# A language-model tower on one Trainium2 core: sequences embedded inside the global steps, weight splits re-placed in GpSimd's order

## The chip, the cores and the metric

The kernel runs on one core of one Trainium2 chip. The metric is the device time of one execution in microseconds (us); lower is better. The engines are TensorE (PE; PEld is its weight load), VectorE (DVE), ScalarE (ACT), GpSimd (POOL) and SyncE (SP), which here only issues transfers.

## What is computed

Eight sequences of 256 tokens are embedded, sent through one global attention, and then through six layers of windowed attention and a gated feed-forward part; the attention output of the global part is added again at the end. Cut to what matters, with V = 50257, D = 256, 16 heads of 64:

```python
h  = jnp.take(tok_weight * ((mask_u < 0.9) / 0.9), x, axis=0)      # (8, 256, 256)
h  = h + global_attention(layernorm(h), W_Q, W_K, W_V, W_O)        # causal, rotary
y  = layernorm(h)
for layer in range(6):
    y = y + local_attention(shift_tokens(y), Wqkv[layer], Wo[layer])   # window 64
    y = y + (a * gelu(gate)) @ W2[layer]     # a, gate = split(layernorm(y) @ W1[layer] + b1)
out = h + y
```

All of it is float32. TensorE multiplies each projection in three parts: the rounded weight `Wh` and the rest `Wl` (weight minus rounded weight) with the rounded input `xsh`, and `Wh` with the input's rest `xsl`. So each layer's weights have to be split once: ScalarE copies the raw weight to the rounded one, then GpSimd subtracts to get the rest.

## The kernel before

Everything stays in on-chip memory: the residual streams `hT` and `xT` of all eight sequences, and one set of weights at a time. The program of each engine is written out by hand as a list of calls in a fixed order; semaphores tie them together. One call of `body` is a step. A step works on up to four sequences at once: it projects queries, keys and values of sequence q, does the attention of sequence a (the one before), the normalisation and the first half of the feed-forward part of f, and the second half of d. There are 8 global steps (the first one, and the first step of layer 0, are mixed), 48 layer steps and 3 closing steps. `bodies` lists them; steps that differ only in the sequence's number are a loop (`Fori`).

Ahead of the first step stands the embedding of all eight sequences. GpSimd issues 32 indirect gathers (weight rows into `qr`, dropout rows into `gu`); VectorE masks, takes the mean off (`embed_centred`), works out the reciprocal root of the variance in 11 small Newton instructions and scales (`embed_normalised`); TensorE turns each tile and ScalarE keeps it in `hT` and `xT`. Only then does ScalarE round the six pieces of the global weights, and GpSimd takes their rests. At the very end, behind the last step, `restore` adds the kept `h` to each sequence, TensorE turns it, ScalarE copies it out and SyncE stores it, for all eight in turn.

What a step does on GpSimd: the reciprocal root of the feed-forward part's variance (`root`, for `ln_spread` on TensorE), eight `add_turned` (the second half of the rotary turn; VectorE's `rotate` makes its two inputs and waits for the add two slots back, since `t2` has two buffers), and in the layers two `norms` and eight `scale_qk`. TensorE's `turn_qk` of the next step waits for these. Between them stand the splits:

- `cut_qkv`, six pieces of each weight set. Pieces 0 to 2 of the next layer are cut in the step of sequence 7, pieces 3 to 5 in the step of sequence 0 of the layer itself.
- `cut_wo`, two halves at once, in the step of sequence 1.
- `cut_w1`, four pieces at once, at the end of the step of sequence 1.

`project(c)` waits for the piece it needs (`g_wl`), `out_project` for both halves of `Wol` (`g_wol`), `up(0)` for all of `W1l` (`g_w1l`). `gate_biases` (VectorE, semaphore `v_bG`) comes right behind `add_ffn`, early in a step; `scale_p(b, u)` scales the attention's probabilities of unit u of four and raises `v_p` by two (three in the global steps).

The global step's lines that matter on VectorE, in their order:

```python
                take_rest(b)
                add_global(b)
                evac_k(b, 0)
                maxima(b, 0)
...
                scale_p(b, 1)
                evac_o(b, 0)
                rotate(b, 3)
                norms(b, 0)
                maxima(b, 2)
                evac_q(b, 3)
```

## Time and profile before

| | before |
|---|---|
| median of 3 runs | 3335.09 us (3334.76 to 3335.28) |
| profiled execution, own time | 3334.14 us |
| its span in the profile | 3332.3 us |
| TensorE busy (matmul / weight load) | 95% / 82% |
| VectorE, ScalarE, GpSimd busy | 81%, 69%, 54% |
| granted TensorE clock, mean | 0.994 of full |

The busy shares are means over the whole run. GpSimd's and VectorE's spans include time in which an instruction had started and did not get on. A matmul's span includes the pipeline's depth, so a busy TensorE is not one at its peak. Line numbers (L1605) are those of the kernel before.

### The profile page before, as it was taken

How to read it: one execution, taken by the hardware profiler on the slowest of the kernel's cores; microseconds unless marked ns; L12 is line 12 of the kernel's file. 1: busy time of each engine (PE TensorE's matmuls, PEld its weight loads, DVE VectorE, ACT ScalarE, POOL GpSimd, SP SyncE). 2: the span in 40 equal slices, each digit the busy share in tenths (PEclk: the TensorE clock that was granted, in tenths of full speed). 3: DMA queues.
4: the chain of work that ended last, by engine and by line, in shares of the span. 5: the costliest groups of instructions: out<-in, count | busy, mean ns of one | idle time of the engine just before them, and what ended most of it. 6: DMA issues, size and time to landing. Idle time of an engine off the chain costs nothing.

```text
span 3332.3 us, 86878 instructions
## 1 busy us (share of the span) xinstructions
PE 3150.5 (95%) x28720; PEld 2747.1 (82%) x28720; DVE 2701.5 (81%) x7976; ACT 2306.7 (69%) x6773; POOL 1808.6 (54%) x1101
## 2 busy tenths in 40 slices
PE   3899998899999999999999999999999999999997
PEld 2777776788888888888888888888888888888886
DVE  6787888888888888878888888888887888888874
ACT  3566666767677777777676767777776768776764
POOL 5321125755567564667555675646675556755550
PEclk9999999999999999999999999999999999999998
DMA  4000011000010000100000100001000001000001
GB/s 117 5 5 4 6 35 48 2 1 0 0 43 32 10 0 0 33 25 28 1 0 7 38 31 10 0 0 33 25 28 1 0 7 37 32 9 0 0 0 51
DMA packets 45098, 58.79 MB, mean 18 GB/s; under 512 B 15632, under 2 KB 32012, under 8 KB 44696
## 3 DMA queue, kind: packets, MB, share of 16 engines
q1 hardware_dynamic: 43288, 51.11, 5.0%
q0 software_dynamic: 1536, 4.20, 0.5%
q8 instruction: 151, 2.47, 0.3%
q14 instruction: 123, 1.01, 0.1%
HBM read 51.10 MB, written 4.19 MB: 17 GB/s over the span
## 4 chain that ended last, share of the span: by engine, by line
PE 70%; DVE 13%; issue 8%; ACT 7%; DMA 0%; POOL 0%; DVEq 0%; ACTq 0%; POOLq 0%; SPq 0%
PE A L477 8%; PE A L479 7%; PE A L478 7%; PE A L651 7%; PE T L497 5%; PE S L524 4%; PE O L569 4%; PE T L549 4%; PE S L592 3%; PE S L594 3%; PE S L595 3%; PE S L639 2%; DVE Pr L1256 2%; PE O L574 2%; DVE t L1278 2%
## 5 line engine op out<-in xcount | busy, mean ns | idle before, releaser
L1576 POOL TENSOR_TENSOR qr<-qr,t 128x512 f32<-128x512 f32 x448 | 585.0, 1306 | 1063.3 <-DVE t L1278 1063.3
L917 ACT ACTIVATE Pr<-Pr,nm 128x128 f32<-128x128 f32 x1536 | 594.4, 389 | 228.4 <-DVE nm L1217 228.2
L477 PE MATMUL A<-Wh,xsh 128*128 128x512 f32 x1344 | 570.2, 424 | 10.7 <-DVE xT L1373 9.6
L479 PE MATMUL A<-Wh,xsl 128*128 128x512 f32 x1344 | 532.5, 396 | 0.0
L478 PE MATMUL A<-Wl,xsh 128*128 128x512 f32 x1344 | 532.4, 396 | 0.0
L1585 POOL TENSOR_TENSOR rn<-ssq,minus_half 128x32 f32<-128x32 f32 x96 | 520.8, 5425 | 0.0
L1597 POOL TENSOR_TENSOR qr<-qr,rn 128x512 f32<-128x512 f32 x384 | 446.0, 1191 | 7.5
L1256 DVE TENSOR_TENSOR Pr<-Pr,rr 128x512 f32<-128x512 f32 x448 | 434.1, 1009 | 7.7
L1217 DVE CUSTOM_DVE_ANT_0 Pr<-S,mk 128x128 f32<-128x128 f32 x1792 | 402.2, 284 | 21.0 <-issue 20.7
L1274 DVE TENSOR_TENSOR qr<-raw,tab 128x512 f32<-128x512 f32 x448 | 378.7, 845 | 9.3 <-ACT raw L850 9.3
L1278 DVE TENSOR_TENSOR t<-raw,tab 128x512 f32<-128x512 f32 x448 | 361.5, 807 | 0.0
L927 ACT ACTIVATE PT<-T 128x512 f32<-128x512 f32 x448 | 246.5, 598 | 158.2 <-PE T L549 156.8
L849 ACT ACTIVATE sq<-A 128x512 f32<-128x512 f32 x384 | 226.0, 588 | 150.2 <-PE A L479 143.2
L477 PEld LDWEIGHTS A<-Wh,xsh 128*128 128x128 f32 x1344 | 253.9, 189 | 73.6 <-issue 17.3
L569 PE MATMUL O<-PT,V 128*64 128x128 f32 x1792 | 283.7, 295 | 22.9 <-ACT PT L927 16.3
L479 PEld LDWEIGHTS A<-Wh,xsl 128*128 128x128 f32 x1344 | 253.8, 189 | 60.4
L850 ACT ACTIVATE raw<-A 128x512 f32<-128x512 f32 x448 | 262.8, 588 | 49.0 <-PE A L479 38.0
L478 PEld LDWEIGHTS A<-Wl,xsh 128*128 128x128 f32 x1344 | 254.5, 189 | 42.9
L917 ACT ACTIVATION_READ_ACCUMULATOR Pr<-Pr,nm 128x1 f32 x1536 | 288.5, 188 | 0.0
L1269 DVE TENSOR_REDUCE ssq<-sq 128x8 f32<-128x512 f32 x384 | 260.2, 678 | 24.2 <-ACT raw L850 23.1
L549 PE MATMUL T<-idf,Pr 128*128 128x128 f32 x1792 | 240.7, 275 | 29.5 <-DVE Pr L1256 17.5
L651 PE MATMUL A<-G,W 128*128 128x256 f32 x1152 | 264.3, 379 | 0.7 <-DVE G L1334 0.7
(157 smaller groups left out, 8329.8 us busy)
## 6 DMA issues: line engine op xcount, KB each, us to landing
Wraw<-in_l_wqkv SPq DMA_DIRECT2D x72, 256.0 KB, 3.0
W1raw<-in_l_w SPq DMA_DIRECT2D x6, 1408.0 KB, 6.0
Wo<-in_l_wo SPq DMA_DIRECT2D x6, 1024.0 KB, 5.6
W<-in_l_w SPq DMA_DIRECT2D x6, 640.0 KB
kept<-hT SPq DMA_DIRECT2D x8, 256.0 KB, 2.5
qr<-kept SPq DMA_DIRECT2D x1, 2048.0 KB, 7.8
tab<-in_tab_l SPq DMA_DIRECT2D x6, 256.0 KB, 3.2
Wraw<-in_wq SPq DMA_DIRECT2D x4, 256.0 KB, 6.0
```

The lines of the kernel that those rows point to most:

```text
L477: mm(ps[:, :], xsh[:, k, toks], Wh[:, k, kind, cols], start=(k == 0 and b.q.kind == "L"), stop=False)
L478: mm(ps[:, :], xsh[:, k, toks], Wl[:, k, kind, cols], start=False, stop=False)
L479: last = mm(ps[:, :], xsl[:, k, toks], Wh[:, k, kind, cols], start=False, stop=(k == KD - 1))
L569: mm(to[:, 0:P], V[:, 0, cols], p[:, 0, :], start=True, stop=True)
L651: last = mm(A[1][:, o * SEQ:(o + 1) * SEQ], W2[:, m, o * P:(o + 1) * P], G[:, m, :], start=(m == 0), stop=(m == MT - 1))
L917: last = f(x, x, ACT.Exp, bias=nm[:, u % 2, i:i + 1], scale=-1.0, accum_out=rs[:, u % 2, i:i + 1])
L1217: return v.tensor_tensor_reduce(to, of, mask, -1.0, 3e38, ALU.add, ALU.min, least_to)
L1256: v.tensor_tensor(x, x, r[:, :, a, :, None].to_broadcast((P, 2, TT, P)), ALU.mult).then_inc(v_p, 1)
L1278: v.tensor_tensor(t2[:, slot % 2, :].rearrange("p (h x d) -> p h x d", x=2, d=32), r.rearrange("p (h x d) -> p h x d", x=2, d=32)[:, :, :: ...
L1576: p.tensor_tensor(chunk(slot), chunk(slot), t2[:, slot % 2, :], ALU.add).then_inc(g_add, 1)
L1585: p.tensor_tensor(rn[:, half, :], ssq[:, half, :], minus_half[:, 0:1].to_broadcast((P, 4 * 8)), ALU.pow).then_inc(g_rn, 1)
L1597: p.tensor_tensor(x, x, rn[:, half, i * 8:(i + 1) * 8, None].to_broadcast((P, 8, DH)), ALU.mult).then_inc(g_rot, 1)
```

## The change

The embedding ahead of the steps is left with sequence 0. Sequence s + 1 is embedded inside global step s: gathers on GpSimd into two small buffers `gwb` and `gub` (in the first step between splits and adds; otherwise behind the adds, one step ahead), `embed_centred`, `embed_variance` and `embed_normalised` among VectorE's work, the power on GpSimd (`embed_root`) in place of the Newton instructions, turns on TensorE, squares and copies on ScalarE. Seven of the eight `restore` go into the second-last step. The global weights' first four pieces are cut beside sequence 0's embedding, the last two in the first step.

In the layers GpSimd's splits get other places, each behind a wait for VectorE (`v_bG`: the copy of the gate biases; `v_p`: the scaling of probabilities), and the ones that stood together are parted: `cut_wo` into two places, `cut_w1` into two larger pieces (now by columns, `W1CUTS`) moved to the step of sequence 2, where the first stands ahead of `root`. ScalarE's rounding of the pieces moves up accordingly. TensorE waits for each half of `Wol` and `W1l` by itself, and `project(3)` of the global step goes ahead of `turn_ps(0)`. VectorE's `variance` of the global step goes ahead of `scale_p(0)`. The loop over global steps 3 to 6 is written out.

```diff
+W1CUTS = (slice(FULL, W1N), slice(0, FULL))
...
             def body(b):                                  # GpSimd
                 later = next_cuts(b)
                 start = b.q is not None and isinstance(b.q.seq, int) and b.q.seq == 0
+                wo = b.a is not None and isinstance(b.a.seq, int) and b.a.seq == 0
+                third = b.q is not None and b.q.kind == "L" and isinstance(b.q.seq, int) and b.q.seq == 2
+                if third or (start and b.a and b.a.kind == "L"):
+                    pool.wait_ge(v_bG, b.n_f + 1)
+                if third:
+                    cut_w1(b, 0)
+                if start and b.a and b.a.kind == "L":
+                    cut_qkv(*later[0])
                 if b.f:
                     root(b)
                 if b.q:
-                    for slot in range(3):
-                        add_turned(b, slot)
-                if b.a and isinstance(b.a.seq, int) and b.a.seq == 0:
-                    cut_wo(b)
+                    add_turned(b, 0)
+                    add_turned(b, 1)
+                if start and b.a is None:
+                    cut_qkv(*later[4])
+                if b.q:
+                    add_turned(b, 2)
+                if third or wo or (later and b.a and not (start and b.a.kind == "G")):
+                    pool.wait_ge(v_p, part(b, 1, 3 if b.a.kind == "G" else 2))
+                if third:
+                    cut_w1(b, 1)
+                if wo:
+                    cut_wo(b, 0)
+                if later and b.a and not (start and b.a.kind == "G"):
+                    cut_qkv(*later[1 if start else 0])
                 if b.q:
                     add_turned(b, 3)
+                if start and b.a is None:
+                    cut_qkv(*later[5])
+                if b.a is None and embeds(b):
+                    gather(b.q.seq + 1)
...
                 if b.q:
                     norms(b, 0)
                     scale_qk(b, (0, 1, 2, 3))
-                if later and not start:
-                    cut_qkv(*later[0])
+                if wo:
+                    cut_wo(b, 1)
+                if later and b.a and not (start and b.a.kind == "G"):
+                    cut_qkv(*later[2 if start else 1])
+                if b.a and embeds(b):
+                    embed_root(b.q.seq + 1)
                 if b.q:
                     add_turned(b, 4)
...
                 if b.q:
                     add_turned(b, 5)
-                if later and not start:
-                    cut_qkv(*later[1])
+                if later and not start and b.a.kind == "L":
+                    pool.wait_ge(v_p, part(b, 3, 2))
+                    cut_qkv(*later[2])
+                if b.a is None and embeds(b):
+                    embed_root(b.q.seq + 1)
                 if b.q:
                     add_turned(b, 6)
                     add_turned(b, 7)
+                if embeds(b) and b.q.seq + 2 < SEQS:
+                    gather(b.q.seq + 2)
+                if b.q:
                     norms(b, 1)
                     scale_qk(b, (4, 5, 6, 7))
-                if later and not start:
+                if later and not start and b.a.kind == "G":
                     cut_qkv(*later[2])
-                if second:
-                    cut_w1(b)
...
-            for s in range(SEQS):
-                pool.wait_ge(gathered[s % 2], 64 * (s // 2))
-                for t in range(s * TT, (s + 1) * TT):
...
+            gather(0)
+            cut_qkv(0, 0)
             pool.wait_ge(zeroed, 5)
+            embed_root(0)
+            pool.wait_ge(v_xs, 1)
+            for i in range(1, 4):
+                cut_qkv(0, i)
             bodies(pool, body)
...
             def gather(s):
+                pool.wait_ge(pe_e, s)
+                pool.wait_ge(pe_n, s)
+                for t in range(TT):
+                    i = s * TT + t
+                    for table, to in ((emb_w, gwb), (emb_u, gub)):
+                        p.indirect_dma_start(out=to[:, t, :], ...).then_inc(gathered, 16)
...
             def global_step(b):                           # VectorE
                 take_rest(b)
                 add_global(b)
                 evac_k(b, 0)
+                if embeds(b) and b.f:
+                    embed_centred(b.q.seq + 1)
                 maxima(b, 0)
...
                 rotate(b, 2)
+                if embeds(b):
+                    embed_variance(b.q.seq + 1)
                 scale_p(b, 1)
                 evac_o(b, 0)
                 rotate(b, 3)
                 norms(b, 0)
                 maxima(b, 2)
+                if embeds(b):
+                    embed_normalised(b.q.seq + 1)
                 evac_q(b, 3)
...
             def global_step(b):                           # TensorE
                 scores(b, 1)
+                project(b, 3)
                 turn_ps(b, 0)
-                project(b, 3)
...
                 values(b, 2)
+                if embeds(b):
+                    embed(b.q.seq + 1)
+                    turn_norm(b.q.seq + 1)
                 project(b, 8)
...
             # end of ScalarE's, TensorE's and VectorE's programs
-            pairs(act, restore)
+            restore(SEQS - 1)
```

## Rows read from the trace of the kernel before

**Rows 1.** Stretches from one step's `xsh` copy to the next; busy us (instructions) by engine.

```profile
96.77:158.70 61.93, 52.77 (x458) 43.22 (x456) 46.61 (x162) 38.06 (x132) 16.81 (x11) 0.94 0.01 1
332.24:390.31 58.07, 53.56 (x484) 45.03 (x483) 45.15 (x169) 36.92 (x130) 11.26 (x9) 1.00 0.01 5
...
1305.32:1361.14 55.82, 55.54 (x518) 49.15 (x517) 46.28 (x135) 40.02 (x119) 31.09 (x20) 1.00 0.00 0
1361.14:1420.65 59.51, 56.43 (x518) 49.08 (x517) 49.48 (x134) 42.86 (x122) 36.99 (x22) 1.00 0.19 57
1420.65:1479.14 58.49, 56.95 (x518) 49.25 (x517) 49.36 (x141) 42.94 (x122) 39.60 (x24) 1.00 0.02 6
1479.14:1538.38 59.24, 57.36 (x525) 50.55 (x524) 47.78 (x135) 44.28 (x122) 39.59 (x23) 1.00 0.13 44
1538.38:1594.49 56.11, 54.14 (x511) 47.85 (x510) 47.27 (x134) 40.02 (x118) 37.07 (x23) 1.00 0.05 14
```

**Rows 2.** Timeline, ScalarE: the `xsh` copies that open two steps, 36 steps apart.

```profile
906.30 0.71 ACT L864 ACTIVATE xsh<-xT 128x256 fp32r<-128x256 f32 x2
...
2963.36 0.71 ACT L864 ACTIVATE xsh<-xT 128x256 fp32r x2
```

**Rows 3.** Timeline of the start: start us, length us, engine, line, operation [idle before <- releaser].

```profile
11.82 0.47 DVE L1521 TENSOR_SCALAR gu<-gu 128x512 f32<-128x512 f32 x1 [2.95 <-DMA gu<-in_emb_u,idx]
...
12.87 3.38 SPq L410 DMA_DIRECT2D Wraw<-in_wv  x2
...
70.00 2.27 DVE L1165 TENSOR_TENSOR xsl<-xT,xsh 128x512 fp32r<-128x512 f32 x1 [7.32 <-ACT xsh L857]
...
72.52 0.77 PE L475 MATMUL A<-bias,pick 128*128 128x512 f32 x1 [9.48 <-DVE xsl L1165]
...
87.13 1.66 POOL L1576 TENSOR_TENSOR qr<-qr,t 128x512 f32<-128x512 f32 x1 [0.63 <-DVE t L1278]
```

**Rows 4.** Transfers issued in the first 80 us: median us from issue to landing.

```profile
gu<-in_emb_u,idx POOLq DMA_INDIRECT x16, 4.9
```

**Rows 5.** Groups of instructions by line and shape: count | busy us, mean ns | idle before.

```profile
L1605 POOL TENSOR_TENSOR Wl<-Wraw,Wh 128x1024 fp32r<-128x1024 f32 x42 | 105.3, 2517 | 20.6 <-ACT Wh L872 20.6
...
L1671 POOL DMA_INDIRECT gu<-in_emb_u,idx x16 | 15.6, 975 | 4.9 <-issue 4.9
...
L1112 ACT ACTIVATE sqF<-xf 128x256 f32<-128x256 f32 x8 | 3.3, 408 | 12.3 <-PE T L793 12.3
...
L1537 DVE TENSOR_TENSOR xf<-xf,ry 128x512 f32<-128x512 f32 x4 | 2.8, 692 | 0.1
```

**Rows 6.** Timeline of a step of sequence 1: VectorE's scaling, GpSimd's `cut_wo`, TensorE.

```profile
1500.82 4.56 DVE L1256 TENSOR_TENSOR Pr<-Pr,rr 128x512 f32<-128x512 f32 x2
...
1501.99 5.61 POOL L1613 TENSOR_TENSOR Wol<-Wo,Woh 128x1024 fp32r<-128x1024 f32 x2
...
1506.03 0.65 PE L549 MATMUL T<-idf,Pr 128*128 128x128 f32 x4 [1.60 <-DVE kT L1207]
```

**Rows 7.** Timeline of an undisturbed layer step: gate biases, root, `ln_spread`.

```profile
1259.12 0.16 DVE L1158 TENSOR_SCALAR bG<-par 128x6 f32 x1
...
1259.94 0.70 POOL L1568 TENSOR_TENSOR ry<-rt,minus_half 128x2 f32<-128x2 f32 x1 [5.36 <-DVE rt L1301]
...
1263.28 0.38 PE L621 MATMUL O<-idf,ry 128*128 128x128 f32 x2
```

**Rows 8.** Timeline of a global step: VectorE ahead of `maxima(0)`; eight turns on TensorE.

```profile
337.89 0.06 DVE L1214 MEMSET gate<- 128x1 f32 x1 [2.78 <-PE S L524]
...
349.86 1.03 PE L497 MATMUL T<-idf,qr 128*128 128x128 f32 x8
```

**Rows 9.** Timeline of the end: VectorE in the second-last step; first and last store.

```profile
3289.82 0.76 DVE L1296 TENSOR_TENSOR xf<-xT,O 128x256 f32<-128x256 f32 x2 [2.77 <-PE O L605]
...
3319.32 0.39 SPq L441 DMA_DIRECT2D out<-sqF  x1
...
3329.74 0.37 SPq L441 DMA_DIRECT2D out<-t  x1
```

More of the change, by code:

```diff
@@ L316, in bodies @@
             g(2, 1, 0)
-            with eng.Fori(3, SEQS - 1) as s:
+            for s in range(3, SEQS):
                 g(s, s - 1, s - 2)
-            g(SEQS - 1, SEQS - 2, SEQS - 3)
             l(0, 0, "G")
@@ L344, in residual, with embeds, closing @@
             return xT[:, k, ds(s, 1), 1 - k:SEQ + 1 - k]
+        def embeds(b):
+            return b.q is not None and b.q.kind == "G" and b.q.seq < SEQS - 1
+        def closing(b):
+            return b.q is None and b.a is None and b.f is not None
         def next_cuts(b):
@@ L662, in body @@
                     held["T0"] = held["T1"] = [(a_pt, part(b, 0, 0))]
+                if b.q and (b.a is None or b.a.kind == "G"):
+                    n = b.n_q + 1 if b.q.kind == "G" else SEQS
+                    turned = held["T0"] if b.a else []
+                    held["T0"], held["T1"] = turned + [(a_e, n)], turned + [(a_n, n)]
                 if b.a is None or b.a.kind == "L":
@@ L984, in global_step @@
                 evac_chunk(b, 2)
+                if start:
+                    cut_qkv(*later[1])
                 cut_wo(b)
@@ L998, in global_step @@
                 evac_o(b, 1)
-                if start:
-                    cut_qkv(*later[2])
                 evac_chunk(b, 6)
@@ L1020, in local_step @@
                 second = b.q is not None and b.q.kind == "L" and isinstance(b.q.seq, int) and b.q.seq == 1
-                if b.a is None and start:
-                    for x in later:
-                        cut_qkv(*x)
                 if b.a:
@@ L1027, in local_step @@
                     take_input(b)
+                if b.a is None and start:
+                    for x in later[4:]:
+                        cut_qkv(*x)
                 if start and b.a:
@@ L1043, in local_step @@
                     evac_p(b, 0)
+                if start and b.a:
+                    cut_qkv(*later[1])
+                if b.a:
                     exps(b, 1)
@@ L1048, in local_step @@
                     warm_table(b, 0, ACT.Gelu)
+                if closing(b):
+                    for s in range(4):
+                        restore(s)
                 if b.q:
                     evac_chunk(b, 4)
+                if later and not start:
+                    cut_qkv(*later[0])
                 if b.a:
@@ L1064, in local_step @@
                 if later and not start:
-                    cut_qkv(*later[0])
+                    cut_qkv(*later[1])
                 if b.a:
                     exps(b, 2)
-                if start and b.a:
-                    cut_qkv(*later[2])
                 if b.q:
@@ L1436, in local_step @@
                     evac_k(b, 1)
+                if closing(b):
+                    for s in range(4):
+                        restore(s)
                 if b.f:
@@ L1559, in _ @@
-            pairs(dve, restore)
+            embed_centred(0)
+            embed_variance(0)
+            embed_normalised(0)
+            bodies(dve, body)
+            restore(SEQS - 1)
         @block.gpsimd
@@ L1626, in body @@
                 start = b.q is not None and isinstance(b.q.seq, int) and b.q.seq == 0
-                second = b.q is not None and b.q.kind == "L" and isinstance(b.q.seq, int) and b.q.seq == 1
-                if start and b.a is None:
-                    for x in later:
-                        cut_qkv(*x)
+                wo = b.a is not None and isinstance(b.a.seq, int) and b.a.seq == 0
[3 more added lines that the diff above has]
+                if third:
+                    cut_w1(b, 0)
+                if start and b.a and b.a.kind == "L":
+                    cut_qkv(*later[0])
                 if b.f:
@@ L1645, in body @@
                     scale_qk(b, (0, 1, 2, 3))
[L1646 to L1647 removed]
+                if wo:
[4 more added lines that the diff above has]
+                    embed_root(b.q.seq + 1)
                 if b.q:
                     add_turned(b, 4)
[L1650 removed]
+                if start and b.a and b.a.kind == "G":
                     cut_qkv(*later[2])
```

324 lines of the change are left out of this document (167 added, 157 removed).

## The prediction

> **What bounds the kernel now.** I read first the busy time by stretch, cut at each step's `xsh` copy. An undisturbed layer step takes 55.82 us with TensorE busy 55.54 of them, so nothing off TensorE can shorten it; VectorE has 9.5 us free in it and GpSimd 24.7 us [rows 1]. Time is to be had only where steps are longer than that, and ahead of and behind the steps. Second, the timeline of the start: TensorE's first projection stands at 72.52 us, behind the embedding of eight sequences and the splits of the global weights [rows 3]. Third, the four steps around a layer boundary (sequences 7, 0, 1, 2): 59.51, 58.49, 59.24 and 56.11 us, together 10.1 us over four undisturbed ones [rows 1]. Between the two copies of rows 2 lie 36 steps and five boundaries: 2057.06 us less 36 x 55.82 = 47.5 us, so 9.5 us for each boundary [rows 1, 2]. Fourth, the end: the stores of eight sequences go out one behind the other from 3319.32 to 3329.74 us [rows 9].
>
> What these stalls are shows beside `cut_wo`. Its two subtractions run on GpSimd from 1501.99 us for 5.61 us; VectorE's two scalings, begun at 1500.82, take 4.56 us for work of 2 x 0.69 us (an instruction of that size in the start takes 0.69), and TensorE waits 1.60 us for what follows on VectorE [rows 5, 6]. So a float32 subtraction on GpSimd and a two-input instruction on VectorE hold each other up; a split costs about its length on VectorE when VectorE has such work, and nothing when VectorE waits or has work of another kind.
>
> **The change part by part,** against the profiled execution's own 3334.1 us.
>
> *Start up to the first projection.* Sequence 0's gathers have landed at 11.82 us [rows 3]. Then: centring, one instruction of 0.47 and three of 0.69, 2.6; squares 2 x 0.41 and two accumulator reads of some 0.2, 1.2; power 0.7 [rows 7]; scaling 0.7; four turns in a cold TensorE about 1.1; copies to `xT` and `xsh` and the rest `xsl`, about 2; semaphore steps 1: 21 us. ScalarE has, ahead of the copy to `xT`, the rounding of four weight pieces; the fourth pair is issued from 12.87 to 16.25 us [rows 3], and if it lands as late as the gathers did (4.9 us, [rows 4]) it is there at 21 and the first projection at 24 to 25. Fewer gathers compete with it now, so 24 is what I take; ends 21 and 27. Gain 48.5.
>
> *First step.* Before, the next step's copy came 24.3 us behind the first projection (72.52 to 96.77, [rows 1, 3]). Now five splits instead of three follow that projection, and the gather of sequence 1 stands behind them. Before, the fourth add ended at 88.8, 16.3 us behind the first projection [rows 3]; plus two splits of 2.5, 21.3; plus four gather issues of (15.6 + 4.9) / 16 = 1.28, 26.4 [rows 5]; landing some 2.5 later, 29; centring 2.6, squares 1.2, variance and power 0.9, 33.7; the last two rotations with GpSimd's adds between them 2.8, scaling 0.7, turns and copy 1.4: 38.6. Behind the waiting centring on VectorE stand rotations 6 and 7, and behind `embed_root` the adds 6 and 7, but TensorE needs only the embedded sequence. So the step is 14.3 longer (ends 8, if the landing hides behind the rotations, and 20). Start and first step together: -34 (ends -26 and -43).
>
> *Embedding in steps 1 to 6.* TensorE gets eight turns, 1.03 us when warm [rows 8]. Centring falls into 2.78 us in which VectorE waits ahead of `maxima(0)` [rows 8]; if sequence data were late there, it would cost all its 2.6. Variance and scaling (0.2 + 0.7) and ScalarE's squares (1.2) stand in the middle, where TensorE waits for VectorE already (58.07 us, 53.56 busy, [rows 1]); I count half of these 2.1 us. Together 2.1 a step (ends 1.0, the turns alone, and 5.0, everything in the open): +12.6 (6 to 30). `gather(s + 2)`, behind the adds, makes `norms` wait, which does nothing in a global step. Step 1 also had `cut_wo` in one go: it is 3.9 us longer than its neighbours [rows 1], of which parting should give 3 back (ends 0 and 4).
>
> Here the Trainium skill speaks against the change. In "SBUF — State Buffer", section "SBUF: two separate sides", it says that gathers issued by GpSimd need it to write their descriptors, and that it is locked out while VectorE runs a copy in its two-port mode. No row here shows such a hold-up; by that rule four gathers, each held by one copy of up to 0.7 us, would add 2.8 us to the first step and nothing elsewhere, since the others are issued a step ahead. The same section calls the port pair that GpSimd and VectorE share an exclusive lock for the length of an instruction; on two-input work the trace agrees [rows 6].
>
> *Steps into layer 0.* The splits in layer 0's first step keep their places. `cut_wo` parted and `cut_w1` moved: -3 (ends -8 and +2).
>
> *The five layer boundaries.* Total GpSimd work is the same. Sequence 7's step (3.7 us over): split 0 moves behind the scaling of unit 1, where VectorE's next work is largely evacuation and reduction; split 2 moves from the very end, where it delayed the next step's turns, to the scaling of unit 3. I expect 1.0 left. Sequence 0 (2.7 over): the first split starts behind the gate biases at (in step time) 1259.28, takes 2.5, and `root` behind it ends at 1262.5, still ahead of `ln_spread` at 1263.28 [rows 5, 7]; VectorE's first rotation is held 0.9. 1.5 left. Sequence 1 (3.4 over, of which 1.6 is ScalarE's rounding of W1 ahead of the next copy): 0.7 left. Sequence 2 (0.3 over): it gets the W1 split ahead of `root`. 1536 columns at 2.5 us per 1024 are 3.8 us [rows 5], so `root` ends at 1263.8 and `ln_spread` is 0.8 late; the rotation behind is held 2.4 us, and what TensorE waits for next, the normalised input of `up(0)` and the scaling of unit 1, is late by about 2. 2.3 left. Sum 5.5 against 9.5: -4 a boundary, -20 in all. Ends: 0 (the new holds cost what the old ones did) and -40 (nearly all hidden).
>
> *The end.* Four restores fit into VectorE's 2.77 us of waiting in the second-last step [rows 9], three more while it waits for `up`; TensorE and ScalarE wait there too. What follows the last `add_ffn` is one sequence, so the last store goes out where the first did: 3329.74 - 3319.32 = -10.4. Ends -12 and -7 (restores hold up `up`).
>
> Sum: -34 + 12.6 - 3 - 3 - 20 - 10.4 = -57.8; 3334.1 - 57.8 = 3276.3. The median lies 1.0 above the profiled time, so 3277 us.
>
> **The rivals.** *The boundaries do not gain* (the old holds return in the steps of sequences 0 and 2): for it, total GpSimd work stays and the W1 split now stands ahead of `root`; against it, GpSimd has 24.7 us free in a step and the long pairs are parted [rows 1, 6]. 3277 + 20 = 3297 us. *The embedding lies in the open* in steps 1 to 6, with each step 5 us longer: VectorE is what TensorE waits for there; against it the 2.78 us gap [rows 8]. 3277 + 17 = 3294 us. *The boundaries gain nearly all:* 3277 - 20 = 3257 us. *Slower than before:* each wait ties GpSimd to VectorE, and its splits then stand unhidden. Per boundary these are six pieces of 2.5, `cut_wo` of 5.6 and W1 with 2816 columns, 6.9: 27.5 us [rows 5, 6]. All in the open: 18 more than the 9.5 now, 5 x 18 = +90, 3297 + 90 = 3387 us. It decides (no gain left) from 9.5 + (3335 - 3297) / 5 = 17 us lost a boundary. Against it: waits end early in the step and only GpSimd's slack is used. *The skill's rule on gathers:* by the trace's instruction lengths 4 x 0.7 us, 3280 us, which lies in the forecast's range.
>
> **How the numbers follow.** Forecast 0.55 (gather rule included, 0.06 of it), boundaries without gain 0.15, embedding in the open 0.11, nearly all gained 0.15, slower 0.03, start undone by late weights or gathers with about no change 0.01. The likeliest case's own range is 3266 to 3290. The range over all, with the ends of the start (-8 to +9) added: 3254 to 3300 us. A measurement of this kernel tells 0.2% (6.7 us) from nothing. Faster 0.96, within 0.2% 0.01, slower 0.03.
>
> **What would show it.** First projection at 24 us and the next step's `xsh` copy near 62; global steps 2 to 6 near 60.2 us; undisturbed layer steps still 55.8; the four steps around a boundary 228.8 instead of 233.4, with the loss now in sequence 2's step and `ln_spread` waiting for the root; two scalings beside `cut_wo` no longer over 4 us; the last `add_ffn` followed by one restore. The prediction is wrong if the first step is over 45 us, if the steps of sequences 0 and 2 are longer than 59 us, or if the undisturbed steps change.

## The result, and the profile after

The changed kernel takes 3301.91 us (median of 4 runs, 3299.43 to 3302.22) against 3335.19 us for the kernel before (4 runs beside them, 3334.76 to 3336.54): ratio 0.9897, 95% interval 0.9885 to 0.9909. It is faster by 33 us where 58 were forecast, and 1.9 us above the forecast's range. The profiled execution took 3299.43 us; its span is 3297.6 us, 34.7 less than the 3332.3 of before.

The steps after, from `xsh` copy to `xsh` copy: the first step, steps 1, 4 and 7, an undisturbed layer step, then the four steps around the boundary from layer 1 to 2 (they answer to [rows 1]; columns as there: length, busy us (instructions) of PE, PEld, DVE, ACT, POOL, then the granted clock, the DMA share and GB/s).

```profile
20.34:63.43 43.09, 26.19 (x96) 19.82 (x96) 25.75 (x23) 11.47 (x21) 30.07 (x19) 0.88 0.22 62
63.43:129.55 66.12, 56.06 (x468) 46.24 (x467) 48.22 (x168) 39.78 (x136) 23.27 (x19) 0.92 0.05 16
246.85:305.51 58.66, 54.55 (x492) 45.95 (x491) 47.45 (x175) 38.43 (x137) 15.65 (x14) 1.00 0.05 15
422.81:485.67 62.86, 55.31 (x484) 46.59 (x483) 48.85 (x169) 39.49 (x134) 18.11 (x12) 0.97 0.15 47
1282.71:1338.51 55.80, 55.52 (x518) 49.13 (x517) 46.50 (x135) 39.98 (x118) 31.05 (x20) 1.00 0.00 0
1338.51:1398.04 59.53, 56.29 (x518) 49.03 (x517) 49.07 (x134) 42.59 (x121) 38.63 (x23) 1.00 0.19 58
1398.04:1458.17 60.13, 56.54 (x518) 49.25 (x517) 51.55 (x141) 42.71 (x122) 38.17 (x23) 1.00 0.01 4
1458.17:1515.25 57.08, 55.80 (x518) 49.07 (x517) 47.14 (x135) 44.16 (x123) 35.98 (x22) 1.00 0.14 46
1515.25:1572.92 57.67, 56.43 (x518) 49.36 (x517) 48.14 (x135) 40.07 (x119) 37.89 (x22) 1.00 0.05 14
```

And the two copies that answer to [rows 2], 36 steps apart:

```profile
883.26 0.71 ACT L914 ACTIVATE xsh<-xT 128x256 fp32r<-128x256 f32 x2
...
2941.30 0.71 ACT L914 ACTIVATE xsh<-xT 128x256 fp32r x2
```

Cut at the same copies, both spans add up in full (the layer stretch "five boundaries" holds 36 steps; what it has over 36 x 55.82 is the boundaries' loss):

| stretch | before | after | measured | forecast |
|---|---|---|---|---|
| start and first step | 96.77 | 63.43 | -33.3 | -34 |
| global step 1 | 61.93 | 66.12 | +4.2 | +2.1 - 3 |
| global steps 2 to 6 | 289.67 | 293.25 | +3.6 | +10.5 |
| global step 7 | 57.91 | 62.86 | +5.0 | 0 |
| first seven steps of layer 0 | 400.02 | 397.60 | -2.4 | -3 |
| five boundaries | 2057.06 | 2058.03 | +1.0 | -20 |
| four undisturbed steps of layer 5 | 223.25 | 223.25 | 0 | 0 |
| last step with a projection, to the end | 145.73 | 133.09 | -12.6 | -10.4 |
| sum | 3332.3 | 3297.6 | -34.7 | -57.8 |

Of the forecast's 57.8 us, 23 are missing. The boundaries account for 21 and steps 1 and 7 for another 10, of which the embedding and the end, both cheaper than forecast, gave 9 back.

*Start.* Timeline after (start us, length us, engine, line, operation):

```profile
11.53 0.43 DVE L1416 TENSOR_SCALAR gub<-gub 128x512 f32<-128x512 f32 x1 [2.37 <-DMA gub<-in_emb_u,idx]
...
21.95 0.77 PE L481 MATMUL A<-bias,pick 128*128 128x512 f32 x1 [2.81 <-DVE xsl L1201]
...
47.67 0.95 POOL L1626 DMA_INDIRECT gub<-in_emb_u,idx  x1 [0.30 <-issue]
...
50.41 1.01 DVE L1416 TENSOR_SCALAR gub<-gub 128x512 f32<-128x512 f32 x1 [5.84 <-DMA gub<-in_emb_u,idx]
...
54.81 0.73 POOL L1633 TENSOR_TENSOR ery<-evar,minus_half 128x2 f32<-128x2 f32 x1 [3.69 <-DVE evar L1429]
...
55.07 0.80 PE L481 MATMUL A<-bias,pick 128*128 128x512 f32 x1 [11.94 <-ACT V L874]
```

The first projection stands at 21.95 us. From there the chain runs as worked out: gathers issued 26.7 us behind it (26.4 forecast), the mask at 28.5 (29), the root ends at 33.6 (33.7). Only the tail is longer: TensorE idles 11.94 us until ScalarE's evacuation `V` at 54.44, which stands behind `embed_squares` on ScalarE.

*Step 7.* Timeline of the two splits behind the scaling of unit 1, then the granted clock behind TensorE's wait (columns as in the first fence of this section):

```profile
450.26 2.39 POOL L1674 TENSOR_TENSOR Wl<-Wraw,Wh 128x1024 fp32r<-128x1024 f32 x1 [1.83 <-DVE PrX L1295]
450.71 2.50 DVE L1310 TENSOR_TENSOR qr<-raw,tab 128x512 f32<-128x512 f32 x1
...
455.12 2.41 DVE L1270 TENSOR_TENSOR nm<-nm,nx 128x2 f32<-128x2 f32 x1
455.12 2.39 POOL L1674 TENSOR_TENSOR Wl<-Wraw,Wh 128x1024 fp32r<-128x1024 f32 x1
458.83 0.16 DVE L1270 TENSOR_TENSOR nm<-nm,nx 128x2 f32<-128x2 f32 x1
...
461.17 2.03 PE L538 MATMUL S<-kT,qz 128*128 128x128 f32 x8 [4.06 <-DVE kT L1243]
...
461.17:466.17 5.00, 4.78 (x48) 4.14 (x48) 4.55 (x14) 2.41 (x7) 0.41 (x1) 0.66 0.00 0
```

The first split holds `rotate(3)` 2.50 us instead of 0.68. The second begins in the same 10 ns as a minimum over 128x2 elements and holds it 2.41 us; its twin at 458.83 takes 0.16. TensorE waits 4.06 us for the `kT` copy behind them, and the 5 us that follow have a granted clock of 0.66: part of them runs at 1.2 instead of 2.4 GHz. Step 1 shows the same with `cut_wo`: holds of 2.48 and 2.39 us, then a wait of 3.08 us. But step 1 also has a wait that its neighbours have not, ahead of its first split:

```profile
87.13 1.13 PE L538 MATMUL S<-kT,qz 128*128 128x128 f32 x8 [2.00 <-DVE kT L1243]
```

In the steps that embed later, TensorE waits 0.76 us at this place. They have `embed_centred` ahead of `maxima(0)`, where VectorE waits anyway; step 1 has no sequence in its feed-forward part, and there the kernel puts `embed_centred` behind `scale_p(0)`, between VectorE's urgent work. That this makes the wait is read from the trace; no run moves it.

*Boundary, sequences 7, 0 and 2.* The same timeline:

```profile
1396.78 0.98 PE L503 MATMUL T<-idf,qr 128*128 128x128 f32 x7 [1.76 <-issue]
...
1408.41 2.47 POOL L1674 TENSOR_TENSOR Wl<-Wraw,Wh 128x1024 fp32r<-128x1024 f32 x1 [5.15 <-DVE bG L1194]
1408.55 2.56 DVE L1219 TENSOR_TENSOR tab<-tab,qks 128x64 f32<-128x64 f32 x2
1410.84 0.70 POOL L1637 TENSOR_TENSOR ry<-rt,minus_half 128x2 f32<-128x2 f32 x1
1411.24 0.35 DVE L1219 TENSOR_TENSOR tab<-tab,qks 128x64 f32<-128x64 f32 x2
...
1416.89 0.43 PE L575 MATMUL O<-PT,V 128*64 128x128 f32 x2 [1.87 <-DVE xf L1342]
...
1525.16 3.50 POOL L1686 TENSOR_TENSOR W1l<-W1raw,W1h 128x1536 fp32r<-128x1536 f32 x1 [4.50 <-DVE bG L1194]
...
1529.82 0.43 PE L629 MATMUL O<-idf,ry 128*128 128x128 f32 x2 [0.65 <-POOL ry L1637]
```

In sequence 0's step the split behind `v_bG` holds the rotary tables that VectorE builds only in this step (`tab`, 2.56 us instead of 0.35 for the same pair later); rotations and normalisation are late by that, and TensorE waits 1.87 us. In sequence 7's step TensorE stands idle for 1.76 us ahead of the turns, for nothing that the profile shows ("issue"); in the trace of before the same stall is there, at 1419.38, with 1.45 us. In sequence 2's step `ln_spread` waits 0.65 us for the root behind the W1 split.

*End.* One restore is left behind the last `add_ffn`; the only store there goes out at 3295.10 us and answers to the eight of [rows 9]:

```profile
3295.10 0.37 SPq L447 DMA_DIRECT2D out<-t  x1
```

### The profile page after: what moved, and what is told of

Same layout as the page of the kernel before. It is cut to its first block and busy times, and to the rows that moved or that the text cites. A ratio compares the mean times of both kernels' runs of the same rounds, so it can differ in the third digit from the quotient of the medians.

```text
span 3297.6 us, 86141 instructions
## 1 busy us (share of the span) xinstructions
PE 3141.8 (95%) x28720; PEld 2741.5 (83%) x28720; DVE 2688.4 (82%) x7888; ACT 2301.3 (70%) x6773; POOL 1796.7 (54%) x1097
## 3 DMA queue, kind: packets, MB, share of 16 engines
q0 software_dynamic: 1536, 4.20, 0.4%
## 5 line engine op out<-in xcount | busy, mean ns | idle before, releaser
L1310 DVE TENSOR_TENSOR qr<-raw,tab 128x512 f32<-128x512 f32 x448 | 430.2, 960 | 18.8 <-ACT raw L880 18.8
L1292 DVE TENSOR_TENSOR Pr<-Pr,rr 128x512 f32<-128x512 f32 x448 | 392.9, 917 | 7.7
L600 PE MATMUL S<-OTh,Woh 128*128 128x256 f32 x896 | 258.7, 289 | 12.4 <-DVE G L1370 10.8
```

The lines of the kernel that those rows point to most:

```text
L1292: v.tensor_tensor(x, x, r[:, :, a, :, None].to_broadcast((P, 2, TT, P)), ALU.mult).then_inc(v_p, 1)
L1310: v.tensor_tensor(qr[:, t, kind, half * HALF:(half + 1) * HALF].rearrange("p (h d) -> p h d", d=DH), r.rearrange("p (h d) -> p h d", d=DH) ...
```

## The experiments

Edits are against the changed kernel unless another is named. Ratios are to the kernel before on the same chip; a run without a ratio is a single execution, and step lengths come from its trace. "Boundary loss" is the 36-step stretch less 36 x 55.82, over five: 9.51 us before, 9.70 after.

**1. The splits of steps 1 and 7 without the wait and one place later: the first behind add 3, the second behind add 5.**

```diff
-                if third or wo or (later and b.a and not (start and b.a.kind == "G")):
-                    pool.wait_ge(v_p, part(b, 1, 3 if b.a.kind == "G" else 2))
+                in_global = b.a is not None and b.a.kind == "G"
+                if not in_global and (third or wo or (later and b.a)):
+                    pool.wait_ge(v_p, part(b, 1, 2))
...
                 if wo:
-                    cut_wo(b, 1)
+                    cut_wo(b, 0 if in_global else 1)
...
+                if wo and in_global:
+                    cut_wo(b, 1)            # behind add_turned(5)
+                if later and not start and in_global:
+                    cut_qkv(*later[1])
```

> In global steps 1 and 7 alone the splits go one place back: without the wait for the scaling, the first behind add 3, the second behind add 5 (in step 7 the third at the end, as in the kernel before). Theory A, GpSimd's two splits close together hold VectorE's rotation 3 and the small minimum in maxima(2), so the keys of unit 3 are late (TensorE waits 4.06 us there in step 7, 3.08 us in step 1): step 7 falls from 62.9 to 58 us, step 1 from 66.1 to 62 or less, total some 9 us less, all other steps unchanged. Rival B, the added waits come from the embedding's work on VectorE or ScalarE: step 7, which embeds nothing, would show nothing of it, and step 1 stays at 66. Rival C, ScalarE's earlier rounding is what is late: both stay.

3295.37 us. The two steps, columns as before:

```profile
63.55:124.80 61.25, 53.30 (x468) 43.81 (x467) 48.30 (x168) 39.82 (x137) 23.05 (x19) 0.97 0.05 15
418.10:476.10 58.00, 53.72 (x484) 45.10 (x483) 47.39 (x169) 39.40 (x134) 19.07 (x12) 1.00 0.17 51
```

Step 1 went from 66.12 to 61.25 and step 7 from 62.86 to 58.00, and TensorE's busy time with them: 9.7 us, waits and slow clock together. For step 7 theory A holds; for step 1 experiment 7 has more to say. The span fell by only 4.0 (3297.6 to 3293.6): the boundary stretch was 3.6 us longer, since sequence 0's steps in layers 2 and 4 took 61.27 and 61.50 us, and layer 0 was 1.8 us longer. Those two steps stand behind a stall of TensorE without a releaser, after which the granted clock was 0.66 for 5 us. Behind the stall of 1.92 us ahead of layer 3 the clock stayed at 1.00, and sequence 0's step took 59.82 us:

```profile
1389.31 1.72 PE L503 MATMUL T<-idf,qr 128*128 128x128 f32 x8 [2.01 <-issue]
...
1389.31:1394.31 5.00, 5.00 (x20) 4.40 (x21) 2.45 (x3) 2.15 (x4) 4.92 (x4) 0.66 0.33 107
```

**2. TensorE's `project(3)` back behind `turn_ps(0)` in the global steps.**

```diff
-                project(b, 3)
                 turn_ps(b, 0)
+                project(b, 3)
```

> TensorE's project(3) of the global steps goes back behind turn_ps(0). I had counted 2.1 us a step for the embedding; steps 3 to 6 became only 0.6 us longer. Theory A, the new order hides 1 us or more of the wait for VectorE's scaling and so paid for part of the embedding: steps 2 to 6 rise from 58.65 to 59.5 or more. Rival, the embedding's work simply lay in gaps and the order does nothing: they stay at 58.65.

Steps 2 to 6 took 293.11 us instead of 293.25: the order is worth nothing, and the embedding's eight turns (+1.0 us of TensorE busy) simply lie mostly in waits that were there. The theory fell. The run's time, 3295.58 us, is 3.9 us under the changed kernel's profiled execution, 1.9 of them in step 7 (60.97 us). That the edit has no part in those is not shown, but step 7 varies without it as well: 61.41 and 63.52 us in experiments 3 and 4, which leave the global steps as they are.

**3. Sequence 0's three splits back in their old places.**

```diff
-                if third or (start and b.a and b.a.kind == "L"):
-                    pool.wait_ge(v_bG, b.n_f + 1)
                 if third:
+                    pool.wait_ge(v_bG, b.n_f + 1)
                     cut_w1(b, 0)
-                if start and b.a and b.a.kind == "L":
-                    cut_qkv(*later[0])
...
-                if start and b.a and b.a.kind == "G":
+                if start and b.a:
                     cut_qkv(*later[0])
                     cut_qkv(*later[1])
```

> In the layers' steps of sequence 0 alone GpSimd's three splits go back to their places of the kernel before (two behind add 3, one behind add 4, no waits); ScalarE keeps its new order. Theory A, the first split ahead of the root holds the small table instructions and rotations that stand before normalise, by one split's length: the step of sequence 0 falls from 59.8 to 60.1 us to the 58.5 of before, five times 1.3 to 1.6 us, and TensorE's wait of 1.87 us for the normalised input is gone. Rival, ScalarE's earlier rounding makes the step longer: it stays near 60.

3294.66 us, boundary loss 9.01. Sequence 0's steps of layers 1, 4 and 5 fell to 58.26, 58.22 and 57.67 (from 59.82, 59.80, 58.61); those of layers 2 and 3 stayed at 59.93 and 59.70. All of layers 2, 3 and 4 follow a jump back of the layer loop with a stall of TensorE; behind the stalls ahead of layers 2 and 3 (2.11 and 1.91 us) the granted clock was 0.66 for 5 us, behind that ahead of layer 4 (2.12 us) it was 1.00. So the old places win 1.6 us where the clock does not hide it.

**4. The same splits and places, without the wait for the gate biases.**

```diff
-                if third or (start and b.a and b.a.kind == "L"):
-                    pool.wait_ge(v_bG, b.n_f + 1)
```

> The wait for the gate biases' copy ahead of the first split is left out in the steps of sequence 0 and 2 of each layer, the order stays. GpSimd is free about 4 us before that copy, and VectorE has evacuations there, then the scaling of unit 0. Theory A1, a split holds whatever two-input work of VectorE it meets: it meets scaling 0 instead of tables and rotations, the root comes earlier, and steps of sequence 0 and 2 are shorter by 1 to 2 us each (60.0 to 58.5, 57.7 to 56.5). Theory A2, the wait earns its place: scaling 0 is held, its turn on TensorE is late, and both steps get longer by 1 us or more.

3290.51 us, boundary loss 7.35. Steps of sequences 0 and 2:

```profile
1397.26:1455.14 57.88, 56.30 (x518) 49.16 (x517) 49.56 (x141) 42.71 (x122) 37.88 (x23) 1.00 0.01 4
...
1512.24:1568.89 56.65, 55.69 (x518) 49.22 (x517) 46.30 (x135) 40.11 (x119) 37.78 (x22) 1.00 0.05 14
```

60.13 became 57.88 and 57.67 became 56.65. What costs is the wait, which puts the split beside the tables and makes the root behind it late. 11.8 us come back over the five boundaries; the span fell by 8.9, since the start, step 7 and the end came out 1.0, 0.7 and 1.6 us longer, which this edit does not touch.

**5. The waits for the scaling taken out.**

```diff
-                if third or wo or (later and b.a and not (start and b.a.kind == "G")):
-                    pool.wait_ge(v_p, part(b, 1, 3 if b.a.kind == "G" else 2))
...
-                    pool.wait_ge(v_p, part(b, 3, 2))
```

> The waits for the scaling (units 1 and 3) are left out in all steps, the order stays. Theory A: splits then start as soon as the add before them is done and lie on the scaling itself, as cut_wo did in the kernel before; steps of sequence 1 go from 57.1 towards 58.5, of sequence 7 from 59.5 to 60.5 or more, of sequence 0 and 2 by 1 us up; total 10 to 20 us more. Rival, the waits are without effect since the adds before them end late anyway: every step within 0.3 us of now.

3341.44 us: 40 more than the changed kernel and more than the kernel before, twice what was expected; boundary loss 17.40. From sequence 2's step:

```profile
1556.53 5.09 DVE L1292 TENSOR_TENSOR Pr<-Pr,rr 128x512 f32<-128x512 f32 x2
...
1557.70 3.36 POOL L1686 TENSOR_TENSOR W1l<-W1raw,W1h 128x1280 fp32r<-128x1280 f32 x1
...
1562.28 0.44 PE L555 MATMUL T<-idf,Pr 128*128 128x128 f32 x2 [2.27 <-DVE kT L1243]
```

Without the wait the split falls onto the scaling, two-input work with TensorE right behind it: 5.09 us for work of 2 x 0.69 [rows 5]. In the new places of the layers' splits these waits are needed. In the global steps they are not: step 1 took 63.03 us without them (66.12 with), step 7 62.04 (62.86).

**6. All layer splits back in their old places, everything else kept** (first GpSimd alone, then ScalarE's rounding too).

```diff
+                second = b.q is not None and b.q.kind == "L" and isinstance(b.q.seq, int) and b.q.seq == 1
...
+                    cut_wo(b, 0)            # both halves behind add_turned(2)
+                    cut_wo(b, 1)
...
+                if second:                  # at the end of sequence 1's step
+                    cut_w1(b, 0)
+                    cut_w1(b, 1)
```

> All of GpSimd's splits in the global and layer steps go back to their places and groups of the kernel before, without the added waits (the first step's stay; the two pieces of W1 are cut one behind the other at the end of the step of sequence 1); embedding, end and ScalarE's order stay those of the changed kernel. Theory A, the re-placing of the splits earned about nothing in all, and everything gained is the start, the first step and the end: span within 5 us of 3297.6, steps of sequence 1 back at 58.5 or more, step 7 back at 58. Rival, the waits are what makes the changed kernel fast (without the scaling waits it took 3339 us): span above 3315 us. The steps of a boundary should sum to about the 233.4 us of before.

> As splits_back, and ScalarE's rounding of the weight pieces in the layer steps goes back to its old places too. What is left of the change is the embedding in the global steps, the start and the end. The difference of the changed kernel to this one is then what the whole re-placing is worth. Theory A, the re-placing earned about nothing in the layers and lost 5 us in step 7: the four steps of a boundary take the 233.4 us of before again (splits_back took 237.3, since ScalarE's copies were early and GpSimd's splits late), step 7 is at 58.0, span about 3293 us, 4 to 5 us less than the changed kernel. Rival, the grouping in the old places is dear by itself: boundaries stay at 237 and the span at 3312.

3315.53 us (ratio 0.9942, 0.9925 to 0.9958) and 3313.64 us (0.9932, 0.9915 to 0.9948), boundary loss 13.19 and 13.04. Both came out 12 to 14 us above the changed kernel, where about 3293 had been expected of the second. That looked like a gain from the re-placing. But the second's steps of sequences 7, 0 and 1 were those of the kernel before (59.45, 58.41, 59.22), and all the loss lay in sequence 2's:

```profile
1061.81 6.76 POOL L1685 TENSOR_TENSOR W1l<-W1raw,W1h 128x1536 fp32r<-128x1536 f32 x2
...
1064.66 4.46 DVE L1291 TENSOR_TENSOR Pr<-Pr,rr 128x512 f32<-128x512 f32 x2
...
1069.95 0.79 PE L483 MATMUL A<-Wh,xsh 128*128 128x512 f32 x1 [3.03 <-DVE xT L1408]
...
1069.95:1074.95 5.00, 5.00 (x12) 3.93 (x13) 2.80 (x7) 1.08 (x2) 1.96 (x2) 0.50 0.00 0
...
1518.70:1578.78 60.08, 56.77 (x511) 49.80 (x510) 47.61 (x134) 40.01 (x118) 36.59 (x21) 0.94 0.04 13
```

This version still subtracts W1 in two instructions of 1536 and 1280 columns, the kernel before in four of 704. VectorE's scalings are held 4.46 us (3.11 us before), TensorE waits 3.03 us (1.69 us before) and then runs 5 us at a granted clock of 0.50, which is 1.2 GHz.

**7. Version 6 with the W1 subtraction in four instructions.**

```diff
-                p.tensor_tensor(W1l[:, :, W1CUTS[i]], ...).then_inc(g_w1l, 1)
+                for k in range(KD):
+                    last = p.tensor_tensor(W1l[:, k, W1CUTS[i]], ...)
+                last.then_inc(g_w1l, 1)
```

> The changed kernel with the layers' splits all back in their old places (as in the run with ScalarE's order back too), but GpSimd's subtraction of W1 in four instructions (768, 768, 640, 640 columns) instead of two of 1536 and 1280; the places, the order and the bytes are the same. Theory A: what made the sequence-2 step 60.08 us there, against 56.11 in the kernel before, is the length of the hold on VectorE. TensorE waited 3.03 us at 1069.95 and then ran at half its clock for some 5 us, where the kernel before waited 1.69 us and stayed at full clock. Then the wait comes back below 2 us, the sequence-2 steps to 56 to 57 us, and the kernel to 3313.6 - 5 x 3.7 = 3295 us; the re-placing of the splits as a whole would then have been worth less than nothing. Rival: it is the cut by columns, or ScalarE's order; then the steps stay at 60 us and the kernel at 3313 us.

3302.34 us (ratio 0.9899, 0.9882 to 0.9915), boundary loss 10.04; sequence 2's steps took 56.0 to 56.3 us in four of the five boundaries and 57.79 in one. The first three lines are from that one, where the granted clock fell to 0.66 behind a wait of 1.82 us; in the other layers of the loop the same wait, 1.82 or 1.83 us, left it at 1.00:

```profile
1061.34 7.50 POOL L1686 TENSOR_TENSOR W1l<-W1raw,W1h 128x768 fp32r<-128x768 f32 x4
...
1064.19 3.25 DVE L1291 TENSOR_TENSOR Pr<-Pr,rr 128x512 f32<-128x512 f32 x2
...
1068.28 0.50 PE L483 MATMUL A<-Wh,xsh 128*128 128x512 f32 x1 [1.82 <-DVE xT L1408]
...
1516.86:1573.11 56.25, 54.15 (x511) 47.86 (x510) 47.12 (x134) 39.99 (x118) 37.13 (x23) 1.00 0.05 14
```

The four take longer in sum (7.50 against 6.76 us) and yet cost 11 us less. This settles the disputed step: with every split in its old place the kernel takes 3302.3 us, with the new places 3301.9. The re-placing as a whole was worth nothing, and the rival "the boundaries do not gain" is shown. By stretches of the two traces the new places give 1.7 us over the five boundaries (0.3 each) and 2.7 us in layer 0, and take 4.9 us in step 7 and 0.8 in step 1; the start and the end were 2.0 and 1.6 us longer in this version, which the places do not explain.

Step 1 is the surprise. With `cut_wo` in one go in its old place it is no shorter than with the new ones:

```profile
65.47:130.83 65.36, 54.08 (x468) 44.77 (x467) 48.17 (x168) 39.80 (x136) 23.69 (x19) 0.95 0.06 16
...
91.98 5.24 DVE L1291 TENSOR_TENSOR Pr<-Pr,rr 128x512 f32<-128x512 f32 x2
```

TensorE waits 2.01 us behind `embed_centred`, then 3.19 and 2.09 us for these two scalings. So of the 4.2 us that step 1 grew, 3.4 are there with `cut_wo` in its old place, beside the embedding; the new place added 0.8, hardly more than the step varies (65.26 to 66.12 us over the runs that keep the new place, 65.01 to 65.36 over those with the old one). Experiment 1's places make the step 4.1 us shorter than the old one.

**8. Experiments 1 and 4 together; then with the layer loop written out as well; then, with the loop written out, `gather(s + 1)` of the first step ahead of the last two splits; then, without that, the four W1 instructions.**

```diff
-            with eng.Fori(1, DEPTH - 1) as layer:
+            for layer in range(1, DEPTH - 1):
```

> The later places in global steps 1 and 7 and the missing gate-bias wait together. The steps are apart from each other, so the gains should add: step 1 61.2, step 7 58.0, steps of sequence 0 near 57.9 to 58.7, of sequence 2 at 56.7. Span 3297.6 - 9.7 - 8 = about 3280 us, 1.6% under the kernel before. If the two hinder each other, a step would lie off its value in the single runs.

> As the one before, with the loop over layers 1 to 4 written out on every engine. The stall of 1.5 to 2 us of TensorE at the end of sequence 7's step stands only where the layer loop jumps back (three times), not in layers 0 and 4. Theory A, it is the jump to far-off instructions: sequence 7's steps in layers 1 to 3 fall from 59.6 to 57.6 and the scatter of the steps behind them (57.9 to 61.3 us over runs) goes; some 6 us less in all. Rival, it is a wait for GpSimd's late splits: no difference, or more time, since four times the code has to be fetched.

> The unrolled kernel with the gather of sequence 1 one place up: behind add 1, ahead of the last two splits of the first step. Theory A, the first step is as long as the chain from that gather (last issue at 48.6 us, landed 50.4, centring, squares, root, two rotations, scaling): two splits of 2.8 us and two adds come out of it, the first step falls from 43.5 by 4 to 8 us. Rival, GpSimd's total work in the step sets it, since 5 us of issues then stand ahead of the splits that projections 8 to 11 wait for: within 1 us of 43.5.

> The version with the global splits behind the step's last scaling, no wait for the gate biases and the layers written out (3268.6 us), with GpSimd's subtraction of W1 in four instructions instead of two. Theory A: VectorE's normalised input for the next projection is held less, the 0.79 us that TensorE waits there in sequence 2's steps is halved; 5 x 0.4 = 2 us, 3266.5 us. Rival: the two pieces lie in slack or the extra instructions cost as much as they save; 3268.6 us, within 1.

| version | us | ratio (95%) | boundary loss |
|---|---|---|---|
| 1 and 4 | 3282.77 | 0.9839 (0.9822 to 0.9855) | 7.47 |
| + loop written out | 3268.63 | 0.9797 (0.9781 to 0.9814) | 4.84 |
| + earlier gather | 3268.52 | 0.9795 (0.9779 to 0.9811) | 4.83 |
| loop written out, W1 in four | 3269.32 | 0.9802 (0.9786 to 0.9819) | 4.95 |

The steps of sequences 7, 0, 1 and 2 with the loop written out:

```profile
1325.53:1382.67 57.14, 55.86 (x518) 49.04 (x517) 48.51 (x135) 42.60 (x121) 36.85 (x23) 1.00 0.16 53
1382.67:1440.53 57.86, 56.00 (x518) 49.13 (x517) 48.89 (x141) 42.76 (x122) 40.19 (x23) 1.00 0.04 11
1440.53:1496.79 56.26, 55.83 (x518) 49.05 (x517) 46.18 (x135) 44.18 (x123) 35.91 (x22) 1.00 0.13 46
1496.79:1553.63 56.84, 55.76 (x518) 49.29 (x517) 47.14 (x135) 40.04 (x118) 37.52 (x22) 1.00 0.04 14
```

Writing the loop out took sequence 7's step from 59.5 to 57.15 where a jump had followed it, and brought sequence 0's to 57.8 or 57.9 in all layers. It also shortened sequence 1's by 0.8 us in every layer of the loop, layer 1 included, which follows no jump: so it changes more than the jump. This is the best version, faster than both kernels. The earlier gather changed nothing: the first step took 43.40 us against 43.86. Nor did four W1 instructions: where the split stands now TensorE waits under 1 us either way (0.8 and 0.95), at full clock.

**9. The kernel before with its layer loop written out** (same diff).

> The kernel before with nothing but the layer loop written out. Theory A, the stall at the end of sequence 7's step is the jump back, whatever the splits: steps of sequence 7 in layers 1 to 3 fall from 59.5 to 57.5 or so, and sequence 0's stop scattering; 6 to 10 us less in all. Rival, it was tied to the new order of the splits: under 2 us.

3324.42 us, ratio 0.9964 (0.9952 to 0.9977), boundary loss 7.23. Sequence 7's and 0's steps:

```profile
1360.62:1418.00 57.38, 56.20 (x518) 49.10 (x517) 49.23 (x135) 42.81 (x121) 34.80 (x22) 1.00 0.17 53
1418.00:1476.17 58.17, 56.18 (x518) 49.24 (x517) 48.86 (x141) 42.82 (x121) 41.65 (x24) 1.00 0.04 11
```

With all splits in their old places, sequence 7's step fell from 59.51 to 57.38: 2.1 of its 3.7 us over belong to the loop. Most of it is the jump back: in layer 4, inside the loop but with no jump behind it, the step took 57.76 us in the kernel before.

## Why the prediction was right and wrong

- **Start and first step: right** (-33.3 against -34), by two errors that cancel: the first projection came at 21.95 instead of 24 us, the first step took 41.5 instead of 38.6 from there. The missing 2.9 us lie behind the embedded sequence's root, where TensorE resumes late and, for its first seven matmuls of 0.63 us and more, at 1.2 GHz. That ScalarE's order (squares ahead of an evacuation) makes it wait is read from the trace and was not tried.
- **The embedding: mis-sized** in steps 2 to 6, 0.7 us a step instead of 2.1, below even the lower end. (Step 1 comes below.) I counted the turns as new time on TensorE. They add 1.0 us of busy time (53.56 to 54.55), but part of it fell into TensorE's waits. `project(3)` has no share in this (experiment 2).
- **The failing step: "the five layer boundaries, -4 each".** Measured +0.2 each. Half of the prediction's own sign of being wrong, steps of sequences 0 and 2 over 59 us, came true: sequence 0's took 59.8 to 60.1 us in four boundaries of five, sequence 2's 57.2 to 57.7. (The -4 was also added up unevenly: its four terms give -4.6 from the 10.1 us of the boundary read, and were set against the mean of 9.5.) By sequence:
  - *Sequence 7* (2.7 forecast, 0 measured): I put the 3.7 us over an undisturbed step down to the splits without looking at where TensorE stood. 2.1 of them belonged to the loop, above all an "issue" stall at its jump back (experiments 8 and 9), which no split changes. In layers 0 and 4, where no jump follows, the new places gained 0.25 us.
  - *Sequence 0* (1.2 gain forecast, 1.6 loss in the boundary shown): I counted one rotation held for 0.9 us behind `v_bG` and overlooked that VectorE builds the layer's rotary tables just there. The other boundaries lost 0.4 to 1.6. Without the wait the loss is gone (experiment 4).
  - *Sequence 1* (2.7 forecast, 2.2 measured) and *sequence 2* (2.0 loss forecast, 1.6 measured) were right in size. In sequence 2's step the mechanism is partly seen: `ln_spread` waits for the root, 0.65 us where 0.8 was forecast, and the rotation is held 2.65 us; how the rest of the 1.6 comes about was not tried.
- **Steps 1 and 7: wrong,** +9.2 together where I had -0.9. I put no price on two splits 5 us apart behind the scaling of unit 1 in a global step. VectorE has two-input work there that TensorE waits for; the wait reached 3 to 4 us, and the clock fell behind it. In step 7 that is the whole story (57.97 us with the old places, experiment 7). In step 1 it hides two other errors: centring did not fall into the gap, since in this step it stands elsewhere, and `cut_wo` beside it would have cost as much in its old place (65.36 us). The 3 us that parting was to give back were there to be had, but only with the places of experiment 1, which takes back all 9.2 us and 0.6 more.
- **The end: right in kind,** -12.6 against -10.4. Runs of otherwise equal ends took 133.1 us at a mean granted clock of 0.99 to 1.00, 134.7 at 0.98 to 0.99 and 136.5 at 0.97, so some 2 us can be the TensorE clock's and not the edit's.
- **The rivals.** "The boundaries do not gain" was the true one, and experiment 7 shows it; its 3297 us was low by the 10 of steps 1 and 7, less the 9 that the embedding and the end gave, and by some smaller terms. "Slower than before" did not happen, but experiment 5 shows how near it is: in the layers' new places the waits I suspected of costing time keep the change ahead, although old places without waits do as well (experiment 7). The waits that do cost are `v_bG`, because of what it puts the split beside, and those of the global steps.
- **The gather rule of the Trainium skill** ("SBUF — State Buffer", section "SBUF: two separate sides"): the changed kernel gave it no occasion. The four gathers of the first step are issued at 43.58, 45.17, 46.42 and 47.67 us, and from 44.57 to 50.41 us VectorE does nothing. In the kernel before, VectorE's mask (0.42 us, one input) falls into several issues: the longest, at 38.89, took 1.47 us instead of 0.95, others 0.95 to 1.09. So a hold-up is not shown, and 0.5 us is the most that it can have been there. Its other sentence, an exclusive lock for the length of an instruction, the trace bears out further than I had used it: a subtraction held an instruction over 128x2 elements for 2.41 us. "Nothing when VectorE has work of another kind", as the prediction has it, is too generous: in the kernel before, the copy of the gate biases, with one input, took 0.86 us instead of 0.16 beside the W1 subtraction, at 1091.93 us.

## What to carry to other kernels

Beside a long GpSimd subtraction ask not how much two-input work VectorE has but how soon TensorE waits for what is queued behind it: even a 128x2 instruction was held for the subtraction's whole length, so a wait helps when it moves the split past VectorE's urgent work, and hurts when it pins the split to some. Before crediting a step's excess to an edit, find TensorE's stall in it and what ended it; one without a releaser that appears only where a loop jumps back is tested by writing the loop out. And when everything but one part is undone as a control, keep the lengths of the instructions too: one long instruction instead of two short ones made an 11 us difference that looked like the edit's.

## What the runs showed of the hardware that was not expected

- A jump back of the layer loop cost TensorE 1.4 to 2.1 us of idle time (three jumps each before and after) ahead of the next step's turns. Behind four of these stalls (1.91 to 2.11 us, experiments 1 and 3) the granted clock was 0.66 for 5 us, and these are the steps of sequence 0 that came out 1.4 to 1.7 us longer than their like in the same run. Writing the loop out was worth 12 us on the kernel before and 14 us on the improved one. That the cause is the fetching of instructions is a guess; the runs show only that the stall goes with the jump.
- What a wait costs afterwards in clock is not settled by its length. All 18 TensorE waits of 3.0 us and more behind the first step, over all runs, were followed by 5 us with a mean granted clock of 0.50 to 0.66, part or all of them at 1.2 GHz. Shorter ones went both ways: 2.75 us was followed by 0.69 in the changed kernel (at 526.39 us) and by 1.00 with experiments 1 and 4 together (at 517.61); 1.69 us by 1.00 three times and by 0.71 once, all in the kernel before; 1.39 us by 0.69 in step 1. Where the clock fell the price was more than the wait: 1.2 us more waiting in sequence 2's step made it 3.8 us longer (experiments 6 and 7).
- Not all of VectorE's two-input work is held by a subtraction on GpSimd. In the kernel before, `xf<-xT,O`, one of whose inputs TensorE has written, started during a split 17 times and took 0.40 to 0.42 us, as ever; the rotations, which read `raw` and `tab`, took 0.85 to 2.89 us instead of 0.68.
